# A four-layer graph network on one core: attention heads multiplied by pairs of tiles, an unrolled scan and a reordered top-p loop

### What does this kernel compute?

```python
# layer 0: graph convolution, layer norm, then a selective scan
h = relu(adj @ x @ gcn_w + gcn_b);  h = layernorm(h)
dA = exp(dt[:, :, None] * A[None]);  dBu = dt[:, :, None] * B[:, None, :] * u[:, :, None]
hst = dA[t] * hst + dBu[t];  y[t] = hst @ C[t]         # 256 channels, 16 states
# layer 1: relu(D^-1/2 (adj + I) D^-1/2 @ (x @ W.T))
# layer 2: three attention heads, averaged, between two GRU cells
att = softmax(where(adj > 0, e_plus, where(adj < 0, e_minus, -9e15)), axis=1)
head = (att * adj) @ (h @ W[head])
# layer 3: two steps of top-p attention
probs = softmax(q @ k.T);  keep the largest until their sum reaches 0.9
A = probs * mask;  A = A / A.sum(-1)
```

### Which lines change?

- Heads: two row tiles share one buffer of transposed blocks. A product now holds 128 features as stationary operand and streams 256 columns; it alternates in groups of four with the transpositions of the next even tile. The row sum is divided out in the multiplication by the adjacency (`scalar_tensor_tensor` for `tensor_tensor`). Results come out transposed, so the stage `supcols` (26 transpositions) is gone.
- Scan: the loop over chunks is unrolled, and the inputs of the next chunk's first state are made without regard to the chunk's end.
- First convolution: column sums by a tree of additions instead of one reduction.
- Top-p: the first guess is made ahead of the masking; of 3327 columns VectorE takes 1664 in the first estimate and 2800 in the second (2400 in both before), ScalarE the rest; the maximum of the next pair's second tile comes ahead of the settling; GpSimd's second power is a reciprocal on VectorE.
- Weights are loaded in the stages that use them.

```diff
-                v.tensor_reduce(colsum[:, b, :], k.AT[:, b].rearrange("p t w -> p w t"), AX, ALU.add).then_inc(s_sum, 1)
+                own(v.tensor_tensor(half_sum[:], k.AT[:, b, 0:13], k.AT[:, b, 13:26], ALU.add))
+                own(v.tensor_tensor(half_sum[:, 0:6], half_sum[:, 0:6], half_sum[:, 6:12], ALU.add))
+                own(v.tensor_tensor(half_sum[:, 0:3], half_sum[:, 0:3], half_sum[:, 3:6], ALU.add))
...
 # scan, VectorE
-            def chunk(i, first):
-                inputs(i, 0)
-                for n in range(DS):
-                    scans(i, n)
-                    if n == 1 and not first:
-                        update(i - 1)
-                    if n + 1 < DS:
-                        inputs(i, n + 1)
-                    if n == 0 and not first:
-                        gate(i - 1)
-            chunk(0, True)
-            with own.loop(NCH - 1, 2) as i:
-                chunk(i + 1, False)
+            inputs(0)
+            for w in range(ALL):
+                i, n = divmod(w, DS)
+                scans(w)
+                if n == 1 and i:
+                    update(i - 1)
+                if w + 1 < ALL:
+                    inputs(w + 1)
+                if n == 0 and i:
+                    gate(i - 1)
...
 # heads
-        ps, acc = st.ps("ps", [P, 7, BANK]), st.ps("acc", [P, 2, P])
+        ps, acc = st.ps("ps", [P, 6, BANK]), st.ps("acc", [P, 2, 2, PW])
...
-                signal(v, v.tensor_tensor(L[:, b, :], L[:, b, :], rows[h][u % 3][:], ALU.mult), s_PA, w + 1)
+                signal(v, v.scalar_tensor_tensor(L[:, b, :], L[:, b, :], rr[:, b:b + 1], rows[h][u % 3][:], ALU.mult, ALU.mult),
+                       s_PA, w + 1)
...
-                        op = pe.matmul(acc[:, 0], PT[:, j, :], SW[h % 2][:, j, :], start=j == 0, stop=j == T - 1)
...
+            tile(0)
+            tile(1)
+            for q in range(ALL // 2):
+                h, c = divmod(q, NPC)
+                w = 2 * q + 2
...
+                for g, n in GROUPS:
+                    pe.wait_ge(s_ev, 7 * (2 * q + 1) + g + 2)
...
+                    for j in range(4 * g, 4 * g + n):
+                        op = pe.matmul(acc[:, q % 2, 0], SW[h % 2][:, j, :], PT[:, j, :], start=j == 0, stop=j == T - 1)
+                    if w < ALL:
+                        transposes(w, g, n)
...
+                if w < ALL:
+                    tile(w + 1)
...
 # top-p
-    CE = 2400
+    CE = (1664, 2800)
...
                 threshold(p, b)
+                if not is_last(p):
+                    first_guess(p + 1, 1 - b)
                 masked(p, b, 0)
                 if not is_last(p):
-                    moments(p + 1, 1 - b)
+                    slope(p + 1, 1 - b)
                 masked(p, b, 1)
-                if not is_last(p):
-                    first_guess(p + 1, 1 - b)
```

More of the change, by code:

```diff
@@ L352, in _ @@
         def _(a):
[L353 to L356, removed]
+            for out, name in ((k.gcnw, "gcnw"), (k.vec, "vec"), (k.win, "win"), (k.early, "early"), (k.wdt, "wdt"), (k.wn, "wn"),
+                              (k.gat, "gat"), (k.gatT, "gatT"), (k.ws, "ws")):
+                a.dma_start(out[:], d[name]).then_inc(k.s_w, 16)
         @st.block.gpsimd
@@ L458, in _ @@
                     for h in range(HEADS):
-                        op = pe.matmul(small[:, 2, 2 * h:2 * h + 2], k.wt[:, AT_GAT + h, :], k.gata[:, h, :], start=True, stop=True)
+                        op = pe.matmul(small[:, 2, 2 * h:2 * h + 2], k.gatT[:, h, :], k.gata[:, h, :], start=True, stop=True)
                     op.then_inc(s_small, 1)
@@ L670, in mamba_scan, with chunk_of, spreads @@
         s_yz, s_wo, s_xt, s_own = st.sem("yz"), st.sem("wo"), st.sem("xt"), st.sem("own")
-        HALF = DS // 2
+        ALL = NCH * DS
         skip = VCOL["L0_gnn_D_skip"]
+        def chunk_of(w):
+            return slice(w // DS * CW, (w // DS + 1) * CW)
         @st.block.tensor
         def _(pe):
[L676 to L686, removed]
+            def spreads(w):
+                b, u, n = w % 2, w // 2, w % DS
+                if u:
+                    pe.wait_ge(s_scan[b], 2 * u)
+                pe.matmul(bb[:, b, 1, :CW], k.sel[:, n, :], k.BC[:, chunk_of(w)], start=True, stop=True).then_inc(s_bb[b], 1)
+                if u:
+                    pe.wait_ge(s_cs[b], u)
+                pe.matmul(cc[:, b, :CW], k.sel[:, DS + n, :], k.BC[:, chunk_of(w)], start=True, stop=True).then_inc(s_cc[b], 1)
             def project(i):
-                pe.wait_ge(s_yz, i + 2)
+                pe.wait_ge(s_yz, i + 1)
                 for m in range(2):
@@ L692, in project @@
                 op.then_inc(s_wo, 1)
-            def chunk(i, first):
-                for n in range(2):
-                    spread_b(i, n)
-                    spread_c(i, n)
-                for n in range(DS):
-                    if n + 2 < DS:
-                        spread_b(i, n + 2)
-                        spread_c(i, n + 2)
-                    if n == 0 and not first:
[L703 to L708, removed]
-            chunk(0, True)
-            with pe.Fori(1, NCH) as i:
-                chunk(i, False)
+                pe.wait_ge(s_xt, i + 1)
+            spreads(0)
+            spreads(1)
+            for w in range(ALL):
+                n = w % DS
+                if w + 2 < ALL:
+                    spreads(w + 2)
+                if n == 0 and w:
+                    project(w // DS - 1)
+                pe.wait_ge(s_hc[w % 2], w // 2 + 1)
+                for m in range(2):
+                    op = pe.matmul(y[:, m, :CW], k.ident[:], HC[:, w % 2, m, :], start=n == 0, stop=n == DS - 1)
+                op.then_inc(s_y[w % 2], 1)
             project(NCH - 1)
@@ L715, in _ @@
         def _(g):
[L716 to L723, removed]
+            for w in range(ALL):
+                b, u = w % 2, w // 2
+                g.wait_ge(s_scan[b], 2 * u + 2)
+                g.wait_ge(s_cs[b], u + 1)
+                if u:
+                    g.wait_ge(s_y[b], u)
+                g.tensor_tensor(HC[:, b], H[:, b], cs[:, b:b + 1, :].to_broadcast([P, 2, CW]), ALU.mult).then_inc(s_hc[b], 1)
@@ L725, in _, with keep_last @@
         @st.block.scalar
         def _(a):
[L727 to L737, removed]
-                    apart(a)
[L739 to L746, removed]
+            def keep_last(w):
+                b = w % 2
+                a.wait_ge(s_scan[b], 2 * (w // 2) + 2)
+                a.activation(last[:, w % DS, :], H[:, b, :, CW - 1], ACT.Copy).then_inc(s_last[b], 1)
@@ new lines, in _ @@
+            for w in range(ALL):
+                b, u, n = w % 2, w // 2, w % DS
+                if u:
+                    a.wait_ge(s_scan[b], 2 * u)
+                    apart(a)
+                for m in range(2):
+                    a.activation(dA[:, b, m, :], k.DT[:, m, chunk_of(w)], ACT.Exp, scale=k.alog[:, m, n:n + 1]).then_inc(s_dA[b], 1)
+                a.wait_ge(s_cc[b], u + 1)
+                if u:
+                    a.wait_ge(s_hc[b], u)
+                a.activation(cs[:, b, :], cc[:, b, :CW], ACT.Copy).then_inc(s_cs[b], 1)
+                if w:
+                    keep_last(w - 1)
@@ L748, in _ @@
+            keep_last(ALL - 1)
+            for b in range(2):
+                a.wait_ge(s_last[b], ALL // 2)
         @st.block.vector
         def _(v):
-            opens(v, s_dB, s_scan, s_yz, s_xt)
             own = Counter(v, s_own)
             own(v.memset(last[:], 0.0))
[L754 to L757, removed]
-                apart(v)
-                v.tensor_tensor(bb[:, b, :, :CW], k.DTU[:, :, ds(i * CW, CW)], bb[:, b, 1:2, :CW].to_broadcast([P, 2, CW]), ALU.mult).then_inc(s_dB[b], 1)
@@ L761, in scans, with inputs @@
[L761 to L766, removed]
+            def inputs(w):
+                b, u = w % 2, w // 2
+                v.wait_ge(s_bb[b], u + 1)
+                if u:
+                    v.wait_ge(s_scan[b], 2 * u)
+                apart(v)
+                v.tensor_tensor(bb[:, b, :, :CW], k.DTU[:, :, chunk_of(w)], bb[:, b, 1:2, :CW].to_broadcast([P, 2, CW]), ALU.mult).then_inc(s_dB[b], 1)
@@ L767, in scans @@
+            def scans(w):
+                b, u, n = w % 2, w // 2, w % DS
+                v.wait_ge(s_dB[b], u + 1)
+                v.wait_ge(s_dA[b], 2 * (u + 1))
+                if u:
+                    v.wait_ge(s_hc[b], u)
+                    v.wait_ge(s_last[b], u)
                 apart(v)
@@ L777, in gate @@
                 v.wait_ge(s_own, own.but())
-                signal(v, v.tensor_tensor(yz, yz, k.ZS[:, :, cols], ALU.mult), s_yz, i + 1)
+                signal_at(v, v.tensor_tensor(yz, yz, k.ZS[:, :, cols], ALU.mult), s_yz, i + 1)
             def update(i):
[L781 to L785, removed]
-                inputs(i, 0)
-                for n in range(DS):
-                    scans(i, n)
-                    if n == 1 and not first:
-                        update(i - 1)
```

(151 more changed lines are left out.)

108 lines of the change are left out of this document (49 added, 59 removed).

### What does the profiler show before the change?

The page is one execution under the profiler, slowest core; times in us unless marked ns, Lnnn a source line. Parts: engine busy times, 40 slices in busy tenths (PEclk is TensorE's granted clock), DMA queues, the critical chain, the costliest instruction groups (busy, mean ns, idle before and its releaser), DMA issues. The chain is left out here.

```text
span 4049.0 us, 51190 instructions
## 1 busy us (share of the span) xinstructions
PE 3077.7 (76%) x17519; PEld 2440.7 (60%) x17519; DVE 3164.3 (78%) x5252; ACT 1972.7 (49%) x3503; POOL 435.3 (11%) x279
## 2 busy tenths in 40 slices
PE   7966666679899678899999677885776477777575
PEld 5822222258777378899997356664665355556463
DVE  7958888830578599888886598998884889899894
ACT  1056555530100266688786555564544365555452
POOL 2002545510000000000000010011000010110010
PEclk9977899899899789999999888997898789888788
DMA  5600000037343266788883011111110111111110
GB/s 215 262 0 0 0 0 0 0 134 283 127 186 148 81 241 229 251 301 287 311 295 121 17 68 68 68 52 51 69 52 34 51 51 65 40 66 51 51 51 34
DMA packets 38963, 446.79 MB, mean 110 GB/s; under 512 B 4446, under 2 KB 4902, under 8 KB 15654
## 3 DMA queue, kind: packets, MB, share of 16 engines
q1 hardware_dynamic: 37596, 441.42, 29.3%
q10 hardware_dynamic: 1104, 2.15, 0.1%
HBM read 416.21 MB, written 27.34 MB: 110 GB/s over the span
## 5 line engine op out<-in xcount | busy, mean ns | idle before, releaser
L1327 PE MATMUL topp_ps<-ident,topp_E 128*128 128x128 f32 x1352 | 229.4, 332 | 299.4 <-DVE topp_rm L1675 297.6
L1327 PEld LDWEIGHTS topp_ps<-ident,topp_E 128*128 128x128 f32 x1352 | 197.5, 174 | 326.8 <-DVE topp_rm L1675 300.3
L1203 ACT ACTIVATE heads_PT<-heads_ps 128x512 f32<-128x512 f32 (+1 forms) x546 | 309.5, 567 | 118.1 <-PE heads_ps L1217 103.7
L1403 ACT ACTIVATE topp_PT<-topp_ps 128x512 f32<-128x512 f32 (+1 forms) x364 | 206.4, 567 | 323.2 <-PE topp_ps L1327 315.5
L707 PE MATMUL scan_y<-HT,ident 128*128 128x416 f32 x512 | 226.0, 566 | 133.0 <-POOL HT L723 127.7
L1307 PE MATMUL topp_mix<-topp_AT,SWl 128*128 128x256 f32 x1352 | 316.0, 393 | 3.1 <-DMA topp_AT<-in_adjT 3.1
L1226 PE MATMUL heads_acc<-SW,heads_PT 128*128 128x128 f32 x2704 | 310.5, 275 | 0.0
L1217 PE MATMUL heads_ps<-ident,heads_L 128*128 128x128 f32 x2028 | 248.9, 282 | 80.1 <-DVE heads_L L1165 79.1
L1226 PEld LDWEIGHTS heads_acc<-SW,heads_PT 128*128 128x128 f32 x2704 | 306.4, 192 | 0.0
L1139 DVE CUSTOM_DVE_ANT_0 heads_L<-heads_M,EP 128x3328 f32<-128x3328 bf16 x78 | 282.8, 3625 | 28.5 <-DMA heads_M<-masks 11.0
L1307 PEld LDWEIGHTS topp_mix<-topp_AT,SWl 128*128 128x128 f32 x1352 | 268.7, 199 | 60.0 <-issue 18.6
(11 more groups left out here) (372 smaller groups left out, 6257.5 us busy)
## 6 DMA issues: line engine op xcount, KB each, us to landing
AT<-in_adjT SPq DMA_DIRECT2D x39, 3328.0 KB, 11.0
topp_AT<-in_adjT SPq DMA_DIRECT2D x52, 1664.0 KB, 6.6
heads_row<-in_adj SPq DMA_DIRECT2D x27, 1664.0 KB, 7.8
XT<-in_adj SPq DMA_DIRECT2D x27, 1664.0 KB, 8.0
heads_M<-masks SPq DMA_DIRECT2D x52, 832.0 KB, 6.3
EP<-in_adj SPq DMA_DIRECT2D x24, 1664.0 KB, 8.0
masks<-heads_M SPq DMA_DIRECT2D x26, 832.0 KB, 6.9
EP<-erows SPq DMA_DIRECT2D x3, 1664.0 KB, 6.6
```

The source lines that it names most:

```text
L1203: signal(a, a.activation(PT[:, 4 * g:4 * g + n, :], ps[:, g, 0:n * P].rearrange("p (t w) -> p t w", w=P), ACT.Copy), s_ev, 7 * w + g + 1)
L1327: op = pe.transpose(ps[:, g % 3, r * P:(r + 1) * P], E[:, b, q, j * P:(j + 1) * P], k.ident[:])
```

### How fast was the old version?

| stretch (us) | stage | TensorE | weight loads | VectorE | ScalarE |
|---|---|---|---|---|---|
| 150 to 200 | first graph convolution | 48.43 | 42.65 | 49.72 | 1.90 |
| 450 to 500 | scan | 30.97 | 13.18 | 41.33 | 25.52 |
| 1500 to 1550 | heads, first head | 42.81 | 42.05 | 46.00 | 33.44 |
| 1850 to 1900 | heads, second head | 49.64 | 49.25 | 43.96 | 40.43 |
| 2600 to 2650 | top-p, first step | 39.50 | 32.80 | 45.15 | 29.37 |
| 3450 to 3500 | top-p, second step | 43.42 | 34.19 | 46.31 | 30.48 |

### What happened to the run time?

New time over old: 0.976, so faster.

The kernel now takes 3958.77 us (median of 4 runs, 3956.55 to 3960.32) beside 4055.34 us before: a ratio of 0.976, 95% interval 0.9743 to 0.9777, or 96.6 us less. The profiled execution took 3958.65 us, that of the kernel before 4050.91.

What follows compares the result with a forecast made beforehand. Bounds went by stage: VectorE in scan, first head and top-p, TensorE in second and third head, and nearly full in the first convolution. Terms of 35, 15, 8, 10, 7 and 42 us sum to 117: 3940 us, range 3895 to 3990.

Steps and rivals of the forecast that it cites:

- the term of 35: Scan: unrolled, VectorE's idle time at a chunk's start, with the refill behind it, goes seven times; 35 us.
- Second and third head, 15 us forecast: Second and third head, TensorE always busy: columns cost nearly the same, a tile gains 0.3 us; 15 us over 52 tiles.
- First head, 8 us forecast: First head, where VectorE is the bound: paired tiles were to give 8 us.
- The dropped stage of 26 transpositions, 10 us forecast,: Behind the heads: dropping the 26 transpositions and their copies gives about 10 us, an estimate.
- First convolution, 7 us forecast: First convolution: tree takes perhaps 7 us a pair against 11.57, but TensorE is nearly full, so some 7 us come free.
- Top-p, 42 us forecast: Top-p, bound by VectorE: fewer columns in its estimates and an earlier first guess together give 42 us.
- the 32: Top-p: fewer VectorE columns save 22 us in each step; the second step's second estimate gives 12 us back.
- The order: Top-p: first guess ahead of the masking hides GpSimd's power and lets ScalarE start its larger share early; 10 us.
- The rival,: Heads become a chain through pairing, 3 us lost a tile in 78; 4100 us, chance of slower 0.04.
- Its other half: Top-p: ScalarE's longer estimates hold VectorE and eat the rest of the gain; same 4100 us case, slower 0.04.

### Why the prediction held, and where its steps did not

The kernel became 96.6 us faster, 4055.3 to 3958.8 us; 117 us were forecast, 3940 us with a range of 3895 to 3990. The time lay in the range, but several terms of the sum were wrong in size and partly made up for each other.

**The main cause is the scan.** With the unrolled scan put alone into the kernel before, the time fell by 60.0 us, to 3994.8 us; the stage itself went from 466.4 to 419.4 us. The forecast was 35 us, for VectorE's idle time at a chunk's start and the refill behind it, seven times. The mechanism was right: in the loop TensorE spread the next chunk's B and C only after the last sum of the chunk before, and VectorE, which sets the pace, sat idle 4.2 us until it had. With the scan unrolled but that order put back, the kernel took 3992.3 us, 33.5 us more, and the idle 4.05 us returned. So the order across the boundary gives 34 of the stage's 47 us, close to the term of 35. Of it 28 us are the idle time (seven times 4.05 us). The refill was TensorE's clock: the projection behind the pause ran at a granted clock of 0.50 at all seven boundaries, took 3.14 us, and VectorE waited 1.05 us for it (1.14 in the kernel before); in the kernel after it took 1.66 to 1.91 us at five of the seven. The Trainium skill, "TensorE: Matmul & The Clock Gate", section "What's actually happening", has a gate that lets through either half or all of the clock's pulses, by how busy TensorE has been; the trace agrees, with 0.50 and 1.00 as the levels. The step that failed put the end of the loops at nothing: the other 13 us of the stage came with it. A state inside a chunk fell from 3.18 to 3.11 us, and the three steps at a boundary from 18.3 to 17.5 us with the old order kept. Which part of the loops cost this was not tested.

**A gain that no step foresaw.** Of the 60.0 us, 13 us came in the top-p stages, whose code had not changed in that kernel (768.0 to 763.9 us and 897.4 to 888.3 us). That it counts toward the forecast is luck. VectorE's passes past a block of code that it skips in most pairs fell from 39.1 to 25.1 us: of 23 such passes 6 were slow before (2.6 to 4.8 us) and one was with the new scan (3.2 us). In every slow pass, and in no quick one, the trace has a packet of the queue that carries instructions. What in the scan's form does this is open: with 64 or 128 empty instructions put ahead of top-p in the kernel before, six passes were slow as well, and the time was 4057.0 and 4055.6 us beside 4055.4. In the whole change some 9 of the 13 us were left.

**Second and third head, 15 us forecast.** From the first masked logits of the second head to the end of the third, the trace of before has 490.0 us and that of after 474.8: 15 us. The argument, that columns cost nearly the same in either shape, held: TensorE's turn fell only from 8.89 to 8.68 us a tile in the second head and from 8.68 to 8.46 in the third, where 0.3 us were forecast. That is 11 us over the 52 tiles; TensorE's idle time in the two heads fell too, from 15.3 to 6.6 us, which the step did not price, so that the size is in part luck. An estimate from the Trainium skill: "TensorE: Matmul & The Clock Gate", section "Back-to-back issue gap", gives a warm isolated matmul N / 2.4 + 2.5 ns, and "FP8 and Floating Point Precision", section "TensorE Precision Notes", gives true f32 four passes; a product of 256 columns then saves four times 2.5 ns against two of 128, 10 ns, which over 13 products a tile is 0.13 us. The trace gives more, 0.21 us a tile.

**First head, 8 us forecast; none came.** Its 26 tiles took 282.9 us before and 285.7 after, and with the old heads put back into the kernel after 281.8: the pairs cost some 3 us here. VectorE bounds them, and it gained little: its small evictions are fewer, but the multiplication with the row sum in it takes 3.69 us where the plain one took 3.61, and its busy time in them fell only from 254.5 to 253.7 us. With the old heads and the dropped stage of 26 transpositions put back, the kernel took 3972.5 us: the whole change of the heads is worth 13.7 us, against 33 forecast with the dropped stage.

**The dropped stage of 26 transpositions, 10 us forecast,** gave 4.5 us between the end of the heads and the first top-p logits (6.3 us with it put back).

**First convolution, 7 us forecast; 0.8 us came.** The step that failed was to take TensorE's small idle share there for time that the tree of additions would set free. VectorE's busy time fell from 49.4 to 34.8 us in the stretch from 100 to 150 us, but TensorE's went from 49.5 to 50.0: both had been at the limit, and the one that was left alone kept it. Four traces with the reduction have 167.0 to 168.4 us for the stage's products, four with the tree 166.1 to 166.4.

**Top-p, 42 us forecast: 32 by fewer columns for VectorE in the estimates of the threshold and 10 by the order, the first guess ahead of the masking.** The two steps gave 30.8 us, of which some 9 were those passes past the skipped block (39.1 to 30.1 us). With 2400 columns put back in both estimates the kernel took 3977.2 us, so the columns give 18.5 us. VectorE's rows fell by 29.1 us, from 212.1 to 183.0, close to the 32; the step failed where it took all of VectorE's saving for time saved. ScalarE's estimates rose from 164.7 to 211.1 us, and VectorE now waits for them 4.5 us over both steps and 2.4 us longer for the logits that ScalarE evicts; 1.6 us more went at the skipped block, and TensorE's work behind VectorE's last instruction took 2.8 us longer. The order gives nothing in the sum: with the same 2400 columns, top-p took 764.3 and 888.2 us in the new order and 763.9 and 888.3 us in the old. VectorE ended 4.6 us sooner over both steps, but TensorE's work behind it took 4.9 us longer, as its own new order put products with the adjacency ahead of the last pair's transpositions; the forecast had no term for that end.

**The rival,** that the pairs make the heads a chain and lose 3 us a tile, did not happen: in the second and third head TensorE was busy in all of every 50 us from 1700 to 2100, and the first head lost 3 us over its 26 tiles. Its other half, that ScalarE's longer estimates hold VectorE up in top-p, came in part: 4.5 us.

By single runs, 60.0 (scan), 18.5 (columns) and 13.7 us (heads) make 92.2 of the 96.6 us; the first holds 4 us in top-p that the whole change did not keep.

### What carries over to other kernels?

A software pipeline has to run through the outer loop's boundary too: where one engine starts its next round only after its own last step, the engine that sets the pace idles once a round, and the engine that paused may come back at half clock. Fewer busy microseconds of the bounding engine are an upper bound on the gain, where another engine takes the work over. And before a gain is put down to a part of a change, compare with a kernel that lacks only that part: here the new order in top-p looked worth 10 us until the same stages were timed without it, and what it gave VectorE was lost at the end of each step.

### What did the runs show of the hardware that was not expected?

- Getting past a block of code that is nearly always skipped cost VectorE 0.96 to 1.24 us as a rule and 2.3 to 4.8 us in some passes. All 31 slow passes of the eight traces have a packet of the instruction queue (q14) in them, none of the 153 quick ones has, and VectorE went on 1.7 to 2.0 us after the packet's start. How many were slow depended on another stage: 6 of 23 passes, 22.4 us, in the kernel with the looped scan; one, 3.2 us, with the unrolled scan in the same kernel.
- At half clock the projection's four records took 3.14 us in place of 1.66. At the boundary shown, TensorE had been idle 2.30 us just before and 3.23 us shortly ahead of that, and busy 3.25 of the 10 us before at a granted clock of 0.84; in the kernel after it had also been idle 2.15 us just before, but busy 5.67 of the 10 us before at 1.00. There the projection got 0.91, took 1.75 us, and the clock fell for the sum behind it, 3.14 us.
